# Output projection: residual loads and output stores at other places in the DMA order, one norm at another place in VectorE's order

## The edit

The residual loads and output stores of a group are placed at other chunks of the same queue. In group 0 residuals 2 and 3 move from the first product to the third and fourth, and the wait for `v_shrow` moves with them. In later groups the first two loads move one chunk earlier, the two stores of the group before go from one chunk of the second product to the end of the first and the second chunk of the second, and the other two residual loads go from the second product to the third and the fourth. The stores of a group's first two tiles move from the last chunk of the seventh product to its second and third. VectorE's `norm` of these tiles moves from behind the scaling of the seventh product's loads of h to behind the first two of them. In group 0 the loads of h per product go from 7, 7, 6, 6, 6 to 5, 5, 7, 8, 7.

```diff
         if _g == 0:
-            SLOTS[_g, 2] = _c1[:7]
-            SLOTS[_g, 3] = _c1[7:14]
-            SLOTS[_g, 4] = _c1[14:] + _c2[:4]
-            SLOTS[_g, 5] = _c2[4:10]
-            SLOTS[_g, 6] = _c2[10:]
+            SLOTS[_g, 2] = _c1[:5]
+            SLOTS[_g, 3] = _c1[5:10]
+            SLOTS[_g, 4] = _c1[10:] + _c2[:1]
+            SLOTS[_g, 5] = _c2[1:9]
+            SLOTS[_g, 6] = _c2[9:]
...
                     if w < NG * NPR * 4:
                         load_ow(w)
-                    if g == 0 and p == 0 and c == 2:
-                        e.wait_ge(v_shrow, 2)
                     if g == 0 and p == 0 and c >= 2:
-                        load_x1(2 * c - 4)
-                        load_x1(2 * c - 3)
-                    if p == 6 and c == 3:
-                        store_out(4 * g)
-                        store_out(4 * g + 1)
-                    if p == 0 and c >= 1 and c <= 2 and g >= 1:
-                        load_x1(4 * g + c - 1)
-                    if p == 1 and c == 1 and g >= 1:
+                        load_x1(c - 2)
+                    if g >= 1 and p == 0 and c < 2:
+                        load_x1(4 * g + c)
+                    if g >= 1 and (p, c) == (0, 3):
                         store_out(4 * g - 2)
+                    if g >= 1 and (p, c) == (1, 1):
                         store_out(4 * g - 1)
-                    if p == 1 and c >= 2 and g >= 1:
-                        load_x1(4 * g + c)
+                    if (p, c) == (2, 1):
+                        if g == 0:
+                            e.wait_ge(v_shrow, 2)
+                        load_x1(4 * g + 2)
+                    if (p, c) == (3, 0):
+                        load_x1(4 * g + 3)
+                    if p == 6 and c in (1, 2):
+                        store_out(4 * g + c - 1)
...
-                for step in SLOTS[g, p]:
+                for n, step in enumerate(SLOTS[g, p]):
+                    if p == 6 and n == 2:
+                        norm(g, 0)
                     make(step)
                 if p == 0 and g >= 1:
                     norm(g - 1, 1)
-                if p == 6:
+                if p == 6 and g == NG - 1:
                     norm(g, 0)
```

## The computation

```python
def bit_linear(x, w, b):
    gamma_x = clip(max(abs(x), axis=-1), 1e-5)
    x_dq = clip(round(x * 127 / gamma_x), -128, 127) * gamma_x / 127
    gamma_w = clip(mean(abs(w)), 1e-5)
    w_dq = clip(round(w / gamma_w), -1, 1) * gamma_w
    return x_dq @ w_dq.T + b

x = layernorm(u + attn(u))                      # 2048 features
h = silu(bit_linear(x, gate_w, gate_b)) * bit_linear(x, val_w, val_b)   # 8192
out = layernorm(x + bit_linear(h, out_w, out_b))
```

## The kernel as it stood

| what | value |
|---|---|
| time, median of 3 (lowest to highest) | 3028.03 us (3023.63 to 3029.57) |
| the profiled execution | 3015.13 us |
| its span on the slowest core (all cores) | 3013.6 us (2997.5 to 3013.6) |
| PE busy | 2825.6 us (94%) |
| DVE busy | 1472.3 us (49%) |
| ACT busy | 1259.7 us (42%) |
| DMA moved | 809.85 MB, mean 269 GB/s |
| chain that ended last | PE 74%, DMA 13%, DVE 5%, SPq 1% |

### Profiler output for the unedited kernel

One profiled execution on the slowest core, in us unless ns is written; L12 is line 12 of the kernel. 1 busy time (PEld: TensorE's weight loads), 2 busy tenths in 40 slices (PEclk: granted clock), 3 DMA queues, 4 the chain that ended last, 5 costly groups with the idle time before them and its releaser, 6 DMA issues.

```text
span 3013.6 us, 32774 instructions; the slowest of 8 cores (2997.5 to 3013.6 us)
## 1 busy us (share of the span) xinstructions
PE 2825.6 (94%) x12748; PEld 1291.0 (43%) x12748; DVE 1472.3 (49%) x1178; ACT 1259.7 (42%) x1126; POOL 72.5 (2%) x20
## 2 busy tenths in 40 slices
PE   6778699999999999999999999999869989989998
PEld 2344344444444444444444444444324434434443
DVE  4555522222354444444587778888554433433311
ACT  3666665655444444444344443454223312222101
POOL 0222200000000000000000000000000000000000
PEclk7777699999999999999999999999989999999999
DMA  7999899998776777776698897996689898787754
GB/s 243 318 314 321 287 328 325 332 327 267 257 256 239 253 248 258 246 258 245 206 297 283 295 311 256 310 303 235 203 278 287 264 294 261 247 280 236 255 173 153
DMA packets 238664, 809.85 MB, mean 269 GB/s; under 512 B 14128, under 2 KB 129136, under 8 KB 166128
## 3 DMA queue, kind: packets, MB, share of 16 engines
q1 hardware_dynamic: 203696, 740.65, 74.3%
q10 hardware_dynamic: 34816, 67.12, 7.3%
HBM read 648.33 MB, written 159.38 MB: 268 GB/s over the span
## 4 chain that ended last, share of the span: by engine, by line
PE 74%; DMA 13%; DVE 5%; DVEq 2%; issue 2%; SPq 1%; ACT 1%; POOL 1%; ACTq 0%; POOLq 0%
PE pA L681 25%; PE pB L681 25%; PE pA L717 11%; PE pB L717 11%; DMA wst<-gw 4%; DMA park<-sg_scr 3%; DMA wst<-h_scr 2%; DMA os<-ow 2%; DMA os<-oq_scr 1%; DVEq L888 1%; DMA out<-zb 1%; PE pB L574 1%; POOL park L1307 1%; DVE oqb L875 1%; DVE oqb L884 1%
## 5 line engine op out<-in xcount | busy, mean ns | idle before, releaser
L681 PE MATMUL pB<-X,wq 128*128 128x512 bf16 x4096 | 896.5, 379 | 8.9 <-DVE sg L934 8.2
L681 PE MATMUL pA<-X,wq 128*128 128x512 bf16 x4096 | 895.8, 379 | 8.9 <-DVE sg L934 4.6
L681 PEld LDWEIGHTS pA<-X,wq 128*128 128x128 bf16 x4096 | 400.9, 98 | 493.6 <-issue 12.7
L681 PEld LDWEIGHTS pB<-X,wq 128*128 128x128 bf16 x4096 | 400.7, 98 | 493.8 <-issue 12.6
L1222 ACT ACTIVATE hq<-wst 128x512 f16<-128x512 int32 x256 | 145.9, 621 | 404.0 <-DVE wst L1025 400.8
L717 PE MATMUL pB<-os,hq 128*128 128x512 fp8e4 x1216 | 276.9, 388 | 31.7 <-ACT hq L1222 24.9
L1264 ACT ACTIVATE habs<-hb 128x2048 f32<-128x2048 f32 x63 | 120.2, 1907 | 393.2 <-DVE hmax L906 215.8
L717 PE MATMUL pA<-os,hq 128*128 128x512 fp8e4 x1184 | 264.6, 383 | 16.4 <-ACT hq L1222 11.1
L1185 ACT ACTIVATE wst<-wst,cols 128x2048 int32<-128x2048 f32 x128 | 254.2, 1987 | 3.6 <-DVEq L866 2.5
L1198 ACT ACTIVATE os<-os,cols 128x2048 int32<-128x2048 f32 x64 | 128.0, 2002 | 270.7 <-DMA os<-ow 270.7
L1025 DVE TENSOR_TENSOR wst<-wst,park 128x1024 int32<-128x1024 f32 x128 | 153.3, 1223 | 163.1 <-DMA wst<-h_scr 161.7
(11 more groups left out here) (138 smaller groups left out, 1844.1 us busy)
## 6 DMA issues: line engine op xcount, KB each, us to landing
os<-ow SPq DMA_DIRECT2D x128, 1024.0 KB, 10.6
wst<-gw SPq DMA_DIRECT2D x124, 1024.0 KB, 11.7
os<-oq_scr SPq DMA_DIRECT2D x75, 1024.0 KB, 7.6
wst<-vw SPq DMA_DIRECT2D x64, 1024.0 KB, 9.2
h_scr<-hb SPq DMA_DIRECT2D x64, 1024.0 KB, 10.7
wst<-h_scr ACTq DMA_DIRECT2D x128, 512.0 KB, 7.0
owb<-oq_scr SPq DMA_DIRECT2D x37, 1024.0 KB, 7.5
oqb<-vw SPq DMA_DIRECT2D x32, 1024.0 KB, 13.9
```

The costliest lines, as they stand in the source:

```text
L681: mm = e.matmul(ps[:, n * 512:(n + 1) * 512], wq[j % NWQ][:, k, :], X[:, k, n * 512:(n + 1) * 512], start=(k == 0), stop=(k == NK - 1))
```

## Expected

The prediction took TensorE to set the time in the output projection, except where weights come late. It counted 29 us from the gaps and 3 from group 0's first products: 3028 - 32 = 2996 us, 8 times in 10 between 2985 and 3014.

## On the chip

The edit saved 0.62% of the run time.

| | before | after |
|---|---|---|
| median | 3028.03 us | 3005.68 us (3003.38 to 3006.05, 4 runs) |
| ratio after to before, 95% interval | | 0.9938 (0.9919 to 0.9957) |
| span of the profiled execution, slowest core | 3013.6 us | 3001.8 us |

The change makes the kernel faster by 0.62%: 19 us by the ratio, 22 us by the medians. The forecast was 2996 us, with a range of 2985 to 3014.

The account below looks back on a forecast made before the run.

Parts of the forecast that it names:

- Where the time would be saved: Output projection, third products of groups 1 and 2: TensorE loses 15.5 and 18.0 us there to late weights; both gaps go.
- the cause that it named: SyncE's queue: a residual load waits there until the store just ahead has landed, holding up the weight load behind it.
- the unbroken third product of the last group: Output projection, last group: it loads no h, and the same product was said to run there without a gap.
- The size of this term: Gaps one group apart in the output projection: 33.5 us lost, of which 29 were counted as gain.
- its strongest rival: Seventh product of group 0 holds 9.5 MB; gaps of some 15 us in three groups, about 3041 us; slower 0.06.
- The first two products: Group 0: two of four residuals, 2 MB, leave the first products; 7 us at 281 GB/s, counted as 3.
- The sum: Whole kernel: 32 us saved, 3028 - 32 = 2996 us; the two DVE norms only move.

## Review

### Why the kernel got faster, by less than predicted

**The main cause.** In the output projection a product of 27.63 us leaves room for about 8.3 MB at the some 300 GB/s at which a core's DMA ran when it was full. Before, the third products of groups 1 and 2 moved some 12.3 MB (weights, loads of h, two residuals and the end of two stores), with the DMA at a share of 0.96 and 0.93, and lost 13.7 and 14.3 us, in the mean of the eight cores; the product ahead of each moved 7.1 MB at a share of 0.81 to 0.83 and lost nothing. The change spreads these stores and residuals over four products: 8.5 MB fall in the third product of group 1, and the two lose 1.3 and 2.5 us. With this part of the change alone the kernel took 3006.19 us, a ratio of 0.9940 to before (0.9921 to 0.9959), where the whole change has 0.9938 (0.9919 to 0.9957).

**Where the time would be saved: right.** The prediction put the gain into two gaps of TensorE, behind late weights, in the third products of groups 1 and 2. They are what closed.

**Why: the cause that it named was the lesser one.** The prediction called it the cause that a residual load waits in SyncE's queue until the store just ahead has landed, and holds up the weight load behind it; that the product carries much other traffic came second. This step failed. With the residual loads moved a chunk later, the weight load behind the first of them left only some 0.3 us late on the slowest core, and on all eight cores the longest wait in the third product of group 1 was for a weight load issued on time ahead of both residuals; yet products 3 to 28 still lost 23.6 of 29.0 us and the time moved by 0.15% only. With SyncE's queue untouched and the loads of h, which are on ScalarE's queue, moved out of the second product, the gaps fell to 4.4 and 3.8 us and the kernel took 3008.47 us. So the bytes make the gaps, and the hold-up in the queue is worth some 5.4 us at most. The Trainium skill says in "DMA: Bandwidth & Descriptors", section "Issuing engines are not separate DMA queues", that transfers started by different engines run on the same 16 DMA engines and interleave; the run that moved only ScalarE's loads agrees, 13.7 us lost going to 4.4.

The trace before showed it: in both gaps of the slowest core the longest wait, 5.62 and 8.59 us, was for a weight load issued on time, ahead of both residuals, which took 19 and 22 us to land. The prediction looked at a load behind the residuals, which left 4 us late and for which TensorE waited 1.37 us. It also took the row of a 27.63 us product at 2833.36 us for the unbroken third product of the last group; that row is its second product. The third, from 2860.61 us, is unbroken too, but with no h to load its DMA wasn't full and its weights weren't held up, so it speaks for neither reason. As the change takes away both the hold-up and the bytes, the forecast of where time is saved came true although the cause named first was the lesser: in that it was lucky.

**The size of this term: 29 us counted, 17.9 measured.** The prediction read 33.5 us in the two gaps of the slowest core, which lost more there than all cores but one, and took 29 of them for the gain; the mean core lost 28.0 us in the two gaps and 29.0 behind its second product in all. And 11.1 us stay, where the prediction left 4.5. Half of that, 5.4 us in the mean and up to 10.2 on one core, is a new gap in the first product of group 1, which moves 9.5 MB where it moved 8.4; on the slowest core its late weight load took 19.66 us, with the DMA at a share of 0.97 and 288 GB/s meanwhile. The prediction had named as its strongest rival that the seventh product, with more h and the two stores, would lose some 15 us in three groups; the seventh products lost nothing, and the gap came one product later, at 5.4 us in one group and hardly in the others (0.6 us and none). Putting the loads of h of group 0 back as they were cut this gap to 2.4 us but opened one of 2.5 us in the fourth product of group 0, and the time (3003.78 us, ratio to before 0.9926, 0.9901 to 0.9951) can't be told from that of the change. What makes the other 2.4 us, the stores of the seventh product or the residuals of group 1 that now come a chunk earlier, was not tried.

**The first two products: 3 us counted, 6.8 measured.** Two of the four residual loads of group 0 leave these products. They lost 49.0 us before and 42.2 after. With all four residuals put back there they lost 50.6, and the kernel took 3013.05 us against 3005.68. The 2 MB at 281 GB/s that the prediction worked out, 7 us, were right, and the cut to 3, for which it gave no reason, was not.

**The sum.** 17.9 and 6.8 are 24.7 us of the projection in the mean of the cores, where 32 were predicted; the median time fell by 22.4 us. The two misses partly cancel, 11 us too much in one term and 4 too little in the other. The time, 3005.68 us, lies in the range of 2985 to 3014; it would with either miss alone, as the range was wide.

### What to carry to other kernels

Where a stage runs close to what the DMA can move, count the bytes of each step over all queues and compare them with the rate of a step that is full. Here what exceeded it came back as lost time, and moving some of the step's traffic to lighter steps took the gap away, on SyncE's queue as on ScalarE's. Before a wait in a queue is blamed for a late load, look at whether the load was issued late or landed late. Read a gap on all cores, since the slowest core of one execution may have a larger gap than most.

### What the runs showed of the hardware

- A full DMA moved 288 to 312 GB/s on a core while all eight ran (the windows shown above with shares of 0.96 to 1.00, 20 to 43 us long). The Trainium skill's "HBM Reference", section "Specifications (TRN2)", gives about 358 GB/s for each core of a pair that share their memory; the full windows here stay below that, and the measured rate is what the count of bytes goes by.
- The issue of a transfer can take many times longer in one place than in another. The residual load that follows a store took 6.05 us to issue in the kernel before, 4.61 and 6.86 us in the one with the loads a chunk later, and a residual load in the first product of group 1 took 8.04 us in the kernel after; the two residuals that the change spread took 0.54 and 0.69 us. A full DMA alone doesn't account for it, as the product of the 0.54 us had a share of 1.00; what does was not tried. On the row the 6.05 us look like a wait for a semaphore in the queue, but the chain has the landing of the store, which the load waits for, ended before this time begins.
- A late weight costs more than its wait. In the gap before, three waits of 5.62, 2.98 and 1.37 us are 9.97 us, and the product lost 15.6: the 32 matmuls behind each of the first two waits took 9.32 and 9.99 us instead of 7.07. Right behind these waits the granted clock is at or near the lower of its two levels, 1.2 GHz (0.53 and 0.50 of 2.4 GHz in the first 5 us), and 1.00 in the rest of the first of the two groups; the 32 matmuls behind the wait of 1.37 us took 7.07 us at 1.00. The windows of this core (columns as above):

```profile
2453.07:2458.00 4.93, 4.93 (x13) 1.76 (x14) 4.65 (x7) 0.00 (x0) 0.00 (x0) 0.53 0.97 264
2458.00:2462.40 4.40, 4.38 (x21) 1.77 (x19) 3.77 (x4) 1.58 (x3) 0.00 (x0) 1.00 1.01 297
2465.37:2470.00 4.63, 4.63 (x11) 1.57 (x12) 0.00 (x0) 0.00 (x0) 0.00 (x0) 0.50 0.97 290
2476.72:2483.41 6.69, 6.69 (x32) 3.03 (x33) 0.00 (x0) 0.00 (x0) 0.00 (x0) 1.00 1.02 342
```
